# One decoder layer on one core: the order of loads, evictions and GpSimd's queue in the setup

## The chip, the cores and the metric

The kernel runs on one core of a Trainium2 chip. The core has five engines, each with its own instruction queue that it works through in order: TensorE (PE, with its weight loads PEld), VectorE (DVE), ScalarE (ACT), GpSimd (POOL) and SyncE (SP), which here issues nearly all DMAs. They are ordered among each other by semaphores only. The metric is device time in microseconds (us) of one execution; each kernel has several runs, and the median is compared.

## The reference

The input `x` is 8 sequences x 256 tokens x 256 features. The layer is

```
x = x + causal_attention(layernorm(x); Wq, Wk, Wv)              # one head, width 256
x = x + cross_attention(layernorm(x), ctx, mask; cWq..cWo, biases)   # 16 heads of 16, ctx: 8 x 77 x 256
x = x + shared_ffn(layernorm(x)) + top2_of_8_experts(layernorm(x))
```

with `layernorm(x) = (x - mean) / sqrt(var + eps)`, scores scaled by 1/sqrt(width), and scores of the second attention set to -1e9 where the mask is 0. The cross attention's weights multiply from the right transposed (`q @ Wq.T`), the first attention's don't.

## The kernel before

Precision first: fp32 operands of large products are split into a high and a low part (`hi` rounded to a shorter type, `lo` the rest). Each product is three matmuls (`product`, lines 291 to 293). So nearly every matmul result has two evictions: ScalarE copies the high part (line 579 is its `copy` helper), then VectorE or GpSimd subtracts to get the low part (VectorE's helper `sub` is line 883).

The 16 tiles of 128 tokens are handled as four pairs of sequences, four tiles each. The attention part is a software pipeline over the pairs: a setup for pair 0 written out by hand, a hardware loop of three passes (each ends one pair's cross attention and begins the next pair's self attention), and a tail that runs into the feed-forward part. Each engine's order in the setup is a hand-written list of helper calls, and it alone decides what runs before what on that engine.

The setup, by engine:

- SP issues, in this order: seven weights into `w_raw` (WQ, WK, WV, CWQ, CWK, CWV, CWO, 256 KB each, all counted on one semaphore `ld_w`), the context `ctx_raw` (`ld_ctx`), the first four token tiles (`ld_x0`), the mask and six small tensors (seven loads on one semaphore `ld_small`), the other twelve token tiles (`ld_x`), and three weights of the shared feed-forward part (`ld_s`). Later it moves the keys into `kb`, sends the values through a DRAM buffer (`v_stored`) into `vb`, and blanks two DRAM buffers of the routed experts.
- TensorE waits for all seven weights, transposes six of them (`transpose_weight`, all but WV), waits until they are evicted, transposes the context (`transpose_context(0..3)`), with `any_key` (a product that tells which mask rows have a key; it needs VectorE's `any_rep`) and `mixing_weight` (WQ times WK transposed, in plain fp32) between them, then the keys of the context and, at line 1465, the transposes of the first normalised tokens (`transpose_x1`). From there: `mixed`, `values`, self attention, and the query projection of the cross attention (`queries`).
- VectorE first waits for all of `ld_small`, makes the mask terms (`mask_add`, `mask_on`, `mask_any`, `any_rep`, and two index casts), and only then evicts transposed weights: two copies and the low parts of `cwqT` and `cwoT` (`w_lo` 2, for which `transpose_context(0)` waits). Then come the first layernorm statistics (`norm_stats`), the four context copies, `norm_apply`. Behind the setup of pair 0 it evicts the queries (`queries`), computes the statistics of the other twelve tiles at once (`norm_stats_ahead`, lines 959 to 966), and goes on to the row maxima of the cross attention scores (`shift`, line 1174) and sums (`sums`).
- ScalarE copies high parts, waits for all of `ld_small` once, behind the copies of the transposed weights, and computes the exponentials (`exps`, line 650).
- GpSimd raises variances to the power -1/2 (`rstd_of` for four, `rstd_ahead` for the twelve, line 445), blanks `kb` and `vb`, subtracts the low parts of the shared weights and of the queries (`queries_lo`, line 472), adds the output bias to x (`add_bias`, line 468) and multiplies the exponentials by the inverse sums (`normalise`, line 479). Its list around the change is

```
rstd_of(1)
blank_values()
rstd_ahead()
queries_lo(0, 0)
queries_lo(0, 1)
add_bias(0)
normalise(0, 0, 0)
```

The first scores of the cross attention (`scores(0, 0, 0)`, line 1532 and following) wait for both low parts of the queries (`q_lo`).

## Time and profile before

| what | value |
|---|---|
| median of three runs | 513.82 us (511.58 to 515.26) |
| profiled execution, its own time | 512.36 us |
| its span, first to last instruction | 510.6 us |
| mean granted TensorE clock | 0.90 |
| busy: PE / PEld / DVE / ACT / POOL | 78% / 69% / 61% / 41% / 35% |

The span is the part of the profiled execution that the trace covers; times in rows count from its start. Busy shares are means over the whole span. The granted clock is a share of 2.4 GHz: 1.00 is 2.4 GHz, 0.50 is 1.2 GHz. A row of a timeline merges neighbouring instructions of one line, with their count behind an x.

### The profile page before, as it was taken

To read this page: it belongs to the slowest core of one execution; us is meant where nothing else is said; L and a number is where in the kernel's file an instruction comes from. 1 tells how busy PE (TensorE), PEld (TensorE's weight loads), DVE (VectorE), ACT (ScalarE), POOL (GpSimd) and SP (SyncE) were. 2 spreads that over 40 slices of the span, in tenths; PEclk is the share of its full clock that TensorE was granted. 3 is DMA by queue.
4 is the path that set the end of the run, shared out by engine and by line. 5 is a ranking of instruction groups with operands and counts; after the bars stand their busy time and mean duration, and the time that the engine had idled before them with its cause. 6 is when DMAs were issued, how large, how long until landed. Compare 5 with 4: busy or idle time off the path is not lost.

```text
span 510.6 us, 8297 instructions
## 1 busy us (share of the span) xinstructions
PE 397.6 (78%) x2616; PEld 353.3 (69%) x2616; DVE 311.8 (61%) x705; ACT 211.5 (41%) x554; POOL 177.7 (35%) x160
## 2 busy tenths in 40 slices
PE   2599456867887887867668569695689999999786
PEld 2477345766776676766567368684689999998666
DVE  0567926686577666776773887349155555675652
ACT  1164225635644554645545315144054444443130
POOL 2054361125222352125411386725740004422720
PEclk9699859999999799999967669588789999999997
DMA  8801439610100101010420006200444445645331
GB/s 229 284 4 22 69 52 290 222 13 15 15 11 3 22 3 22 0 18 7 99 80 1 1 0 207 82 22 22 171 138 149 141 142 174 214 136 166 92 94 41
DMA packets 63105, 44.34 MB, mean 87 GB/s; under 512 B 30067, under 2 KB 59875, under 8 KB 63075
## 3 DMA queue, kind: packets, MB, share of 16 engines
q1 hardware_dynamic: 60003, 35.55, 25.1%
q0 software_dynamic: 3072, 8.39, 5.2%
q8 instruction: 18, 0.29, 0.2%
q14 instruction: 12, 0.10, 0.1%
HBM read 22.48 MB, written 20.19 MB: 84 GB/s over the span
## 4 chain that ended last, share of the span: by engine, by line
PE 52%; DVE 16%; POOL 10%; issue 10%; ACT 8%; SPq 2%; DMA 2%; DVEq 0%; POOLq 0%; ACTq 0%
PE psS L291 5%; PE psS L293 5%; PE psS L292 5%; ACT c_exp L650 4%; PE psO L291 4%; POOL c_prob L479 4%; PE psO L292 3%; PE psO L293 3%; PE psM L291 3%; PE psE L1546 3%; PE psE L291 2%; PE psM L292 2%; PE psM L293 2%; PE psE L292 2%; PE psE L293 2%
## 5 line engine op out<-in xcount | busy, mean ns | idle before, releaser
L479 POOL TENSOR_TENSOR c_prob<-c_exp,c_inv 128x616 f32<-128x616 f32 x32 | 43.1, 1371 | 134.5 <-DVE c_inv L1181 73.5
L650 ACT ACTIVATE c_exp<-psS,c_neg_max 128x77 f32<-128x77 f32 x256 | 57.7, 370 | 23.3 <-DVE c_neg_max L1174 22.2
L535 POOL DMA_INDIRECT y_back<-ys_dram,slot_i x32 | 31.7, 990 | 80.4 <-DMA ys_dram<-y_rows 63.8
L1546 PE MATMUL psE<-ident,c_prob 128*128 128x128 f32 x160 | 29.4, 302 | 30.3 <-DVE c_probT_lo L883 18.3
L883 DVE TENSOR_TENSOR c_probT_lo<-psE,c_probT_hi 128x512 fp32r<-128x512 f32 (+1 forms) x48 | 28.7, 598 | 29.5 <-ACT c_probT_hi L579 29.5
L1546 PEld LDWEIGHTS psE<-ident,c_prob 128*128 128x128 f32 x160 | 19.5, 150 | 37.3 <-DVE c_probT_lo L883 29.7
L579 ACT ACTIVATE c_probT_hi<-psE 128x512 fp32r<-128x512 f32 (+1 forms) x48 | 26.0, 543 | 39.8 <-PE psE L1546 39.6
L1532 PE MATMUL psS<-mask_add,ident_b 128*128 128x308 bf16 x64 | 21.7, 339 | 20.4 <-POOL qT_lo L472 12.7
L524 POOL DMA_INDIRECT xs_dram<-xn,slot_i x32 | 32.7, 1021 | 11.7 <-issue 8.3
L1179 DVE TENSOR_REDUCE c_sum<-c_exp 128x8 f32<-128x616 f32 x32 | 25.2, 788 | 11.8 <-ACT c_exp L650 11.8
L883 DVE TENSOR_TENSOR hT_lo<-psS,hT_hi 128x512 fp32r<-128x512 f32 x24 | 16.6, 691 | 25.6 <-ACT hT_hi L579 25.6
L291 PE MATMUL psS<-e_w_hi,xsT_lo 128*128 x96 | 29.8, 311 | 1.5 <-DVE xsT_lo L883 1.4
L579 ACT ACTIVATE xsT_hi<-psM 128x512 fp32r<-128x512 f32 x24 | 14.4, 600 | 39.7 <-PE psM L1636 39.7
L1174 DVE TENSOR_REDUCE c_neg_max<-psS 128x8 f32<-128x616 f32 x32 | 25.0, 789 | 9.4 <-PE psS L293 9.4
L291 PE MATMUL psS<-kb,qT_lo 128*128 128x308 f32 x64 | 29.2, 456 | 0.0
L293 PE MATMUL psS<-e_w_hi,xsT_hi 128*128 x96 | 27.4, 285 | 0.0
L292 PE MATMUL psS<-e_w_lo,xsT_hi 128*128 x96 | 27.3, 285 | 0.0
L291 PE MATMUL psS<-xf_hi,s_w_lo 128*128 128x512 f32 x64 | 26.1, 408 | 0.0
L292 PE MATMUL psS<-xf_lo,s_w_hi 128*128 128x512 f32 x64 | 26.0, 406 | 0.0
L293 PE MATMUL psS<-xf_hi,s_w_hi 128*128 128x512 f32 x64 | 26.0, 406 | 0.0
L1532 PEld LDWEIGHTS psS<-mask_add,ident_b 128*128 128x128 bf16 x64 | 6.7, 105 | 27.5 <-POOL qT_lo L472 11.1
L883 DVE TENSOR_TENSOR xsT_lo<-psM,xsT_hi 128x512 fp32r<-128x512 f32 x24 | 16.5, 689 | 14.1 <-ACT xsT_hi L579 14.1
(258 smaller groups left out, 1377.6 us busy)
## 6 DMA issues: line engine op xcount, KB each, us to landing
xs_dram<-xn SPq DMA_DIRECT2D x2, 3072.0 KB, 15.3
xs_rows<-xs_dram SPq DMA_DIRECT2D x24, 256.0 KB, 3.1
ys_dram<-y_rows SPq DMA_DIRECT2D x24, 256.0 KB, 2.2
e_w_lo<-in_L_ffn_ew SPq DMA_DIRECT2D x16, 256.0 KB, 5.1
x<-in_x SPq DMA_DIRECT2D x1, 1536.0 KB, 8.9
s_raw<-in_L_ffn_sw SPq DMA_DIRECT2D x3, 512.0 KB, 9.0
out_x<-x SPq DMA_DIRECT2D x3, 512.0 KB, 3.5
vb<-v_dram SPq DMA_DIRECT2D x64, 20.0 KB, 2.2
```

Source lines behind the costliest of these rows:

```text
L291: nc.tensor.matmul(out, ll, rh, start=start and n == 0, stop=False)
L292: nc.tensor.matmul(out, lh, rl, start=False, stop=False)
L293: last = nc.tensor.matmul(out, lh, rh, start=False, stop=stop and n == len(terms) - 1)
L479: g.tensor_tensor(c_prob[:, f, 0:KEYS, :].rearrange("p k h -> p h k"), c_exp[:, f, :, :], rep(c_inv[:, f, :], 2, [P, HT, KEYS]), ALU.mult) ...
L524: g.indirect_dma_start(out=xs_dram[h], out_offset=bass.IndirectOffsetOnAxis(ap=slot_i[:, h, k, at:at + 1], axis=0), in_=xn3[t // TP][:, t ...
L535: g.indirect_dma_start(out=y_back[:, t % ROWS_BACK, k, :], out_offset=None, in_=ys_dram[h], in_offset=bass.IndirectOffsetOnAxis(ap=slot_i[ ...
L579: return a.activation(out, in_, ACT.Copy, scale=scale)
L650: last = a.activation(c_exp[:, f, h, :], psS[:, 2 * f + h // HB, (h % HB) * KEYS:(h % HB) * KEYS + KEYS], ACT.Exp, bias=c_neg_max[:, f, h: ...
L883: return d.tensor_tensor(out, in0, in1, ALU.subtract)
L1179: d.reduce_sum(c_sum[:, f, :], c_exp[:, f, :, :], AX).then_inc(xs_sum, 1)
L1532: t_.matmul(out.rearrange("p (h k) -> p h k", k=KEYS), ident_b[:, :], rep(mask_add[:, t % 2, :], 1, [P, HB, KEYS]), start=True, stop=False)
L1546: last = t_.transpose(psE[:, (g - 4 * n) * P:(g - 4 * n + 1) * P], c_prob[:, f, c * KROWS:(c + 1) * KROWS, :].rearrange("p k h -> p (k h)" ...
```

## The change

- SP: each weight gets a semaphore of its own. WV moves from third place to behind the mask. The mask gets a semaphore of its own (`ld_mask`); the other six small loads keep `ld_small`.
- TensorE: the transposes wait for their weight alone. `mixing_weight` moves ahead of `transpose_context(2)`, and `any_key` behind it.
- VectorE: the weight evictions come first. The mask terms move behind `context_copy(1)`, wait for the mask alone, and now stand ahead of the first statistics. Context copies 2 and 3 stay behind those. Waits for the small loads stand ahead of the first `context_values_bias` and the first `queries`.
- ScalarE: the wait for the small loads moves behind `mixing_weight_hi` and `value_weight_hi`; the latter waits for WV.
- GpSimd: `queries_lo(0, 0)` and `(0, 1)` move ahead of `rstd_ahead()`.

No operation and no transfer is added or left out.

```diff
--- before.py
+++ after.py
@@ -223,7 +223,8 @@
                              for h in range(HALVES)] for w in "xy")
 
 
-        ld_w, ld_ctx, ld_small, ld_x0, ld_x = (sem(n) for n in ("ld_w", "ld_ctx", "ld_small", "ld_x0", "ld_x"))
+        ld_ctx, ld_mask, ld_small, ld_x0, ld_x = (sem(n) for n in ("ld_ctx", "ld_mask", "ld_small", "ld_x0", "ld_x"))
+        ld_w = [sem(f"ld_w{n}") for n in range(7)]
         ld_s = sem("ld_s")
         ld_e1, ld_e2 = ([sem(f"ld_{w}_{e}") for e in range(NE)] for w in ("e1", "e2"))
 
@@ -300,12 +301,13 @@
         def _(sp):
             def rows(w):
                 return w.rearrange("(t p) n -> p t n", p=P)
-            for n, w in ((WQ, Wq), (WK, Wk), (WV, Wv), (CWQ, cWq), (CWK, cWk), (CWV, cWv), (CWO, cWo)):
-                sp.dma_start(w_raw[:, n, :, :], rows(w)).then_inc(ld_w, 16)
+            for n, w in ((WQ, Wq), (WK, Wk), (CWQ, cWq), (CWK, cWk), (CWV, cWv), (CWO, cWo)):
+                sp.dma_start(w_raw[:, n, :, :], rows(w)).then_inc(ld_w[n], 16)
             sp.dma_start(ctx_raw[:, :, :], ctx_in.rearrange("b k d -> k b d")).then_inc(ld_ctx, 16)
             xr = x_in.rearrange("b (t p) d -> p (b t) d", p=P)
             sp.dma_start(x[:, 0:TP, :], xr[:, 0:TP, :]).then_inc(ld_x0, 16)
-            sp.dma_start(mask_i[:, :, :], mask_in[0, 0].rearrange("(t p) k -> p t k", p=P)).then_inc(ld_small, 16)
+            sp.dma_start(mask_i[:, :, :], mask_in[0, 0].rearrange("(t p) k -> p t k", p=P)).then_inc(ld_mask, 16)
+            sp.dma_start(w_raw[:, WV, :, :], rows(Wv)).then_inc(ld_w[WV], 16)
             sp.dma_start(bq_col[:, :], cbq.rearrange("(t p) -> p t", p=P), allow_slow_non_contiguous=True).then_inc(ld_small, 16)
             sp.dma_start(bk_col[:, :], cbk.rearrange("(t p) -> p t", p=P), allow_slow_non_contiguous=True).then_inc(ld_small, 16)
             sp.dma_start(bv_rep[:, :], cbv.partition_broadcast(P)).then_inc(ld_small, 16)
@@ -463,7 +465,7 @@
 
                 pool.wait_ge(xn_ready, nth(2, p, 1))
                 if isinstance(p, int) and p == 0:
-                    pool.wait_ge(ld_small, 16 * 7)
+                    pool.wait_ge(ld_small, 16 * 6)
                 xs = x[:, bass.ds(TP * p, TP), :]
                 g.tensor_tensor(xs, xs, rep(bo_rep[:, :], 1, [P, TP, D]), ALU.add).then_inc(bo_added, 1)
 
@@ -489,9 +491,9 @@
             shared_weight_lo(2)
             rstd_of(1)
             blank_values()
-            rstd_ahead()
             queries_lo(0, 0)
             queries_lo(0, 1)
+            rstd_ahead()
             add_bias(0)
             normalise(0, 0, 0)
             normalise(0, 0, 1)
@@ -587,13 +589,13 @@
             copy(wT[:, CWVT, :, :], psM[:, 0, :].rearrange("p (t n) -> p t n", t=DT)).then_inc(wT_copied, 1)
             act.wait_ge(wT_done, 6)
             copy(cwoT.hi[:, :, :], psM[:, 1, :].rearrange("p (t n) -> p t n", t=DT)).then_inc(w_hi, 1)
-            act.wait_ge(ld_small, 16 * 7)
 
             def mixing_weight_hi():
                 act.wait_ge(wqk_done, 1)
                 copy(wqk.hi[:, :, :], psE[:, :].rearrange("p (t n) -> p t n", t=DT), D ** -0.5).then_inc(w_hi, 1)
 
             def value_weight_hi():
+                act.wait_ge(ld_w[WV], 16)
                 copy(wv.hi[:, :, :], w_raw[:, WV, :, :]).then_inc(w_hi, 1)
 
             def context_keys_hi(j):
@@ -718,6 +720,7 @@
 
             mixing_weight_hi()
             value_weight_hi()
+            act.wait_ge(ld_small, 16 * 6)
             context_keys_hi(0)
             transposed_hi(0, 0)
             transposed_hi(0, 1)
@@ -883,17 +886,6 @@
                 return d.tensor_tensor(out, in0, in1, ALU.subtract)
 
 
-            dve.wait_ge(ld_small, 16 * 7)
-            d.tensor_scalar(mask_add[:, :, :], mask_i[:, :, :], 0.0, MASKED, ALU.is_equal, ALU.mult)
-            d.tensor_scalar(mask_on[:, :, :], mask_i[:, :, :], 0.0, None, ALU.not_equal).then_inc(setup_dve, 1)
-            dve.wait_ge(route_consts, 1)
-            d.tensor_copy(iota_ef[:, :], iota_e[:, :])
-            d.tensor_copy(iota_jf[:, :], iota_j[:, :])
-            dve.wait_ge(setup_dve, 1)
-            d.reduce_max(mask_any[:, :], mask_on[:, :, :], AX).then_inc(setup_dve, 1)
-            dve.wait_ge(setup_dve, 2)
-            d.tensor_copy(any_rep[:, :, :], rep(mask_any[:, :], 2, [P, QT, P])).then_inc(any_rep_set, 1)
-
             for n, w in enumerate((WQT, WKT)):
                 dve.wait_ge(wT_done, n + 1)
                 d.tensor_copy(wT[:, w, :, :], psS[:, n, :].rearrange("p (t n) -> p t n", t=DT)).then_inc(wT_copied, 1)
@@ -902,6 +894,18 @@
             dve.wait_ge(w_hi, 2)
             sub(cwoT.lo[:, :, :], psM[:, 1, :].rearrange("p (t n) -> p t n", t=DT), f32(cwoT.hi[:, :, :])).then_inc(w_lo, 1)
 
+            def mask_terms():
+                dve.wait_ge(ld_mask, 16)
+                d.tensor_scalar(mask_add[:, :, :], mask_i[:, :, :], 0.0, MASKED, ALU.is_equal, ALU.mult)
+                d.tensor_scalar(mask_on[:, :, :], mask_i[:, :, :], 0.0, None, ALU.not_equal).then_inc(setup_dve, 1)
+                dve.wait_ge(route_consts, 1)
+                d.tensor_copy(iota_ef[:, :], iota_e[:, :])
+                d.tensor_copy(iota_jf[:, :], iota_j[:, :])
+                dve.wait_ge(setup_dve, 1)
+                d.reduce_max(mask_any[:, :], mask_on[:, :, :], AX).then_inc(setup_dve, 1)
+                dve.wait_ge(setup_dve, 2)
+                d.tensor_copy(any_rep[:, :, :], rep(mask_any[:, :], 2, [P, QT, P])).then_inc(any_rep_set, 1)
+
             def mixing_weight_lo():
                 dve.wait_ge(w_hi, 3)
                 d.scalar_tensor_tensor(wqk.lo[:, :, :], psE[:, :].rearrange("p (t n) -> p t n", t=DT), D ** -0.5,
@@ -928,6 +932,8 @@
                 sub(kT[:, 1, m, at], k32[:, m, at], f32(kT[:, 0, m, at])).then_inc(k_lo, 1)
 
             def context_values_bias(j):
+                if j == 0:
+                    dve.wait_ge(ld_small, 16 * 6)
                 dve.wait_ge(v_done_c, j + 1)
                 d.tensor_tensor(v32[:, 2 * j:2 * j + 2, :], psS[0:KEYS, j, :].rearrange("p (b n) -> p b n", b=2),
                                 rep(bv_rep[0:KEYS, :], 1, [KEYS, 2, D]), ALU.add).then_inc(v_biased, 1)
@@ -1197,10 +1203,11 @@
                 xs = x[:, bass.ds(TP * p + 2 * b, 2), :]
                 d.tensor_tensor(xs, psO[:, :].rearrange("p (t n) -> p t n", t=2), xs, ALU.add).then_inc(xo_added, 1)
 
+            context_copy(0)
+            context_copy(1)
+            mask_terms()
             dve.wait_ge(ld_x0, 16)
             norm_stats(0, 0)
-            context_copy(0)
-            context_copy(1)
             context_copy(2)
             context_copy(3)
             norm_apply(0, 0)
@@ -1235,6 +1242,7 @@
             transposed_lo(1, 1)
             context_values_lo(2)
             context_values_lo(3)
+            dve.wait_ge(ld_small, 16 * 6)
             queries(0, 0)
             queries(0, 1)
             dve.wait_ge(ld_x, 16)
@@ -1410,10 +1418,11 @@
                         last = t_.transpose(out[:, i * D + o * P:i * D + o * P + P], w_raw[:, w, o, i * P:i * P + P], ident[:, :])
                 return last
             pe.wait_ge(consts, 1)
-            pe.wait_ge(ld_w, 16 * 7)
             for n, w in enumerate((WQ, WK, CWQ, CWK)):
+                pe.wait_ge(ld_w[w], 16)
                 transpose_weight(psS[:, n, :], w).then_inc(wT_done, 1)
             for n, w in enumerate((CWV, CWO)):
+                pe.wait_ge(ld_w[w], 16)
                 transpose_weight(psM[:, n, :], w).then_inc(wT_done, 1)
             pe.wait_ge(wT_copied, 4)
 
@@ -1674,9 +1683,9 @@
 
             transpose_context(0)
             transpose_context(1)
+            mixing_weight()
+            transpose_context(2)
             any_key()
-            transpose_context(2)
-            mixing_weight()
             transpose_context(3)
             context_keys(0)
             transpose_x1(0, 0)
```

## Rows read from the trace of the kernel before

**Rows 1.** Chain that ended last, 0 to 110 us: start us, us, what.
```profile
28.78 1.06 PE psM L1465 x8
...
58.10 6.30 issue
```

**Rows 2.** Timeline of the setup, 0 to 30 us: start us, us, engine, line, operation, [idle before, releaser].
```profile
4.87 1.11 SPq L307 DMA_DIRECT2D x<-in_x  x1
...
9.53 3.63 PE L1410 MATMUL psS<-ident,w_raw 128*128 128x128 f32 x16 [9.53 <-DMA w_raw<-in_L_xattn_Wo]
...
16.49 0.24 DVE L887 TENSOR_SCALAR mask_add<-mask_i 128x154 bf16<-128x154 int32 x1 [16.49 <-DMA r_raw<-in_L_ffn_router_w]
...
17.50 1.28 DVE L899 COPY wT<-psS 128x512 f32<-128x512 f32 x2
...
19.89 1.40 DVE L947 BATCH_NORM_STATS2 stats<-x 128x6 f32<-128x256 f32 x4
...
20.12 1.26 PE L1441 MATMUL psS<-ident,ctx_raw 77*128 77x77 f32 x8 [6.09 <-DVE cwoT_lo L883]
...
21.99 1.04 POOL L441 TENSOR_TENSOR rstd<-var_eps,neg_half 128x4 f32<-128x4 f32 x1 [17.55 <-DVE var_eps L955]
...
27.25 1.38 DVE L979 TENSOR_SCALAR xn<-x,mv,rstd 128x256 f32<-128x256 f32 x4
```

**Rows 3.** Loads by issue, 0 to 100 us: count, KB each, median us from issue to landing.
```profile
ctx_raw<-in_ctx SPq DMA_DIRECT2D x1, 616.0 KB
x<-in_x SPq DMA_DIRECT2D x1, 512.0 KB, 10.1
```

**Rows 4.** Timeline behind the setup, 44.6 to 72 us.
```profile
59.32 0.63 ACT L579 ACTIVATE qT_hi<-q 128x512 fp32r<-128x512 f32 x1 [0.75 <-DVE q L1165]
...
64.44 2.27 POOL L445 TENSOR_TENSOR rstd<-var_eps,neg_half 128x12 f32<-128x12 f32 x1 [6.33 <-DVE var_eps L966]
66.67 2.48 POOL L472 TENSOR_TENSOR qT_lo<-q,qT_hi 128x512 fp32r<-128x512 f32 x2
...
69.11 2.37 POOL L468 TENSOR_TENSOR x<-x,bo_rep 128x1024 f32<-128x1024 f32 x1
...
69.21 0.44 PE L1532 MATMUL psS<-mask_add,ident_b 128*128 128x308 bf16 x1 [10.71 <-POOL qT_lo L472]
...
71.51 0.80 DVE L1174 TENSOR_REDUCE c_neg_max<-psS 128x8 f32<-128x616 f32 x1 [7.15 <-PE psS L293]
```

**Rows 5.** Stretches: us, busy us and count of each engine, granted clock, DMA share, GB/s.
```profile
20.00:26.00 6.00, 5.88 (x24) 5.21 (x25) 3.08 (x13) 0.00 (x0) 1.04 (x1) 0.50 0.70 246
28.78:58.60 29.82, 27.50 (x160) 21.84 (x160) 21.57 (x52) 16.36 (x34) 16.72 (x6) 1.00 0.09 16
...
69.00:77.00 8.00, 7.07 (x27) 5.80 (x28) 3.19 (x5) 3.67 (x16) 3.79 (x3) 0.50 0.33 31
```

**Rows 6.** The tile s_raw, 0 to 60 us: its instructions, duration, first and last start.
```profile
L319 SPq DMA_DIRECT2D s_raw<-in_L_ffn_sw x3: 712/866/2626, 12.5 to 16.1; - x3
L579 ACT ACTIVATE s_w_hi<-s_raw x3: 1051/1051/1055, 33.9 to 38.4; 128x1024 fp32r<-128x1024 f32 x3
...
DMA to landing us min/median/max: 8.5/9.0/9.7
```

**Rows 7.** Timeline, 75 to 82 us: GpSimd and ScalarE behind the first scores.
```profile
75.43 1.32 POOL L479 TENSOR_TENSOR c_prob<-c_exp,c_inv 128x616 f32<-128x616 f32 x1 [3.95 <-DVE c_inv L1181]
...
78.05 3.57 ACT L650 ACTIVATE c_exp<-psS,c_neg_max 128x77 f32<-128x77 f32 x16 [1.77 <-DVE c_neg_max L1174]
```

**Rows 8.** Timeline of SyncE's queue, 55 to 112 us.
```profile
67.01 10.43 SPq L338 DMA_DIRECT2D vb<-v_dram  x16
```

**Rows 9.** Timeline, 248 to 256 us, VectorE and GpSimd at once.
```profile
251.51 1.39 DVE L947 BATCH_NORM_STATS2 stats<-x 128x6 f32<-128x256 f32 x4
...
252.24 2.56 POOL L479 TENSOR_TENSOR c_prob<-c_exp,c_inv 128x616 f32<-128x616 f32 x2 [7.00 <-PE psE L1546]
```

**Rows 10.** Timeline of VectorE, 55 to 112 us, beside a GpSimd product.
```profile
109.00 2.35 DVE L979 TENSOR_SCALAR xn<-x,mv,rstd 128x256 f32 x4 [0.40 <-POOL rstd L441]
```


## Prediction, made before the change was run

> **What bounds the kernel now.** I read the chain that ended last first. From 28.78 us, where TensorE takes up the first normalised tokens, it runs through matmuls and their evictions with hardly a gap; then GpSimd's blanking of `vb` ends at 58.10 and 6.30 us follow in which the chain shows nothing [rows 1]. So two stretches can be shortened: the setup ahead of 28.78, and what follows 58.10.
>
> The timeline of the setup shows why it takes so long. TensorE starts at 9.53, when the last of seven weights lands, though all are waited for together. VectorE does nothing until 16.49, when the last small load (the router weight) lands; the mask terms take it to 17.50, and only then does it evict the transposed weights, four operations up to 19.89. TensorE waits 6.09 us for the last of them, and transposes the context from 20.12 [rows 2]. The load of `ctx_raw` is not what it waits for: 616 KB, issued just ahead of the first tokens, which land 10.1 us after their issue at 4.87, so at 15.0 [rows 2, 3].
>
> After 58.10 the blame in the chain is easily misread. GpSimd is idle 6.33 us until VectorE has the twelve variances, then raises them to a power (2.27 us, from 64.44), and only at 66.67 takes up the low parts of the queries, whose high parts ScalarE had finished at 59.95 (59.32 + 0.63). The scores need them, so VectorE gets its first scores at 71.51, after 7.15 us of idleness [rows 4]. That is a queue in the wrong order, not work. Neither stretch is bound by an engine: TensorE runs at a granted clock of 0.50 (1.2 GHz) from 20 to 26 and from 69 to 77, for want of earlier work [rows 5].
>
> **The change, part by part. Setup.** The value weight leaves the front of SP's queue for a place behind the mask. Between the last weight (9.53) and the first tokens (15.0) the queue lands 616 + 512 = 1128 KB, 206 KB per us [rows 2, 3], so one weight of 256 KB (128 partitions x 2 x 256 fp32) less takes 1.2 us at most off what is behind it; I take 1.1. The last weight then lands at 8.4, the tokens at 13.9. The context, at its share of the bytes, landed at 9.53 + 5.5 x 616/1128 = 12.5, so now at 11.4. No row shows the mask's landing: it can't be before the tokens ahead of it (13.9) nor, since just as many bytes go ahead of the router weight as before, after 16.5 [rows 2]. I take 14.5, near the first end, since it is 77 KB right behind them.
>
> With weights transposed as they land, the evictions run ahead of 8.4 but for the last: its four transposes, ScalarE's copy, VectorE's subtraction (0.6 each, four such operations in 17.50 to 19.89) [rows 2] end by 10.5. So the context's landing at 11.4 now starts TensorE, and two chains decide when the tokens can be transposed:
> - The context: from 20.12 TensorE works without a pause on context transposes, the mixing product and `any_key`, and norm_apply starts at 27.25 behind the last context copy, 7.13 us later; the token transposes start 1.53 after that [rows 1, 2]. 11.4 + 7.13 + 1.53 = 20.1. I leave the clock at 0.50 there, as before [rows 5]. `any_key`, moved behind the mixing product, finds the mask terms done (15.5).
> - The mask: 14.5 + 1.0 (mask terms, 16.49 to 17.50) + 2.1 (first statistics until GpSimd starts, 19.89 to 21.99) + 1.1 (power, with its wake-up) + 1.53 = 20.2.
>
> I take 20.3, a gain of 28.78 - 20.3 = 8.5 us. Its ends: a mask at 13.9 with the context a little earlier gives 19.7 (9.1 us); a mask at 16.5 gives 22.2 (6.6 us); a context that lands only with the tokens at 13.9 gives 22.6 (6.2 us).
>
> What else hides: the moved value weight lands ahead of the router weight's 16.5, and ScalarE wants it after the mixing product at about 18. The wait for the small loads (now six) moves on ScalarE to just ahead of the first key bias, past 18; on VectorE ahead of the first value bias, well behind the token transposes, with the query evictions behind it; on GpSimd it stands only ahead of `add_bias`. All find it met at 16.5, price nothing. One cover is thin: ScalarE's first copy of the shared weights, with the second mixed eviction queued behind it, waits for three loads, the last issued at 16.1 and landing 8.5 to 9.7 us later (24.6 to 25.8); it ran at 33.9 and would now run at 25.4 [rows 6]. Price 0 to 0.5 us; I take nothing.
>
> **GpSimd's order.** From 28.78 to 58.60 TensorE is busy 27.50 of 29.82 us at a clock of 1.00 [rows 5], dependent on nothing that stays behind, so this stretch moves as a block by 8.5. `vb` is then blank at 49.6, the second high part ready at 51.45, and its low part (2.48 us for two) ends at 52.7; scores start there, against 69.21 - 8.5 = 60.7. Another wait takes its place: VectorE has the twelve statistics ahead of the first `shift`, up to 64.4 - 8.5 = 55.9. The first score half needs about 2.3 us even at half clock (69.2 to 71.51), so it is ready at 55.0; VectorE is late, by 0.9. First `shift` at 56.0, against 71.51: 15.5 us, of which 15.5 - 8.5 = 7.0 are due to the new order [rows 4].
>
> From there the exps and sums of VectorE and ScalarE decide, so they keep their distance. GpSimd has less cover than before: power 55.9 to 58.2, `add_bias` (2.37) to 60.6, and the first normalise, which started at 75.43 on VectorE's inverse after 3.95 us of idleness [rows 4, 7], is wanted at 59.9 and starts 0.7 late. Its reader, the third exps, waits for VectorE's third `shift` anyway (ScalarE took it up at 78.05 [rows 7], now 62.5), and it ends at 61.9. That costs nothing, with 0.6 us to spare.
>
> SP's queue moves by 8.5 only, 7 less than the loop. `v_stored`, for which both VectorE and ScalarE wait ahead of the loop, came at 67.01, now at 58.5, wanted at 62 to 66. It is covered [rows 8]. The second pair's keys, behind it in SP's queue, are wanted only at the end of the loop's first pass.
>
> **Sum.** 8.5 + 7.0 = 15.5 us. The profiled execution took 512.36, which gives 496.9. It lies 1.46 below the median of 513.82, so for the median I say 513.8 - 15.5 = 498.3.
>
> **Two engines side by side.** The low parts now run on GpSimd while VectorE does statistics. Rows: four statistics took 1.39 us with GpSimd's products starting inside them, and those took 1.28 each (2.56 for two) [rows 9]; but four `norm_apply` operations took 2.35 beside a product [rows 10], against 1.38 alone [rows 2]. So statistics seem free, normalisations not. The Trainium skill (SBUF — State Buffer, "Who interferes with whom") says that VectorE and GpSimd share one pair of ports as an exclusive lock, and that a VectorE instruction with at most one SBUF input, outside the two-port modes, keeps off it. By that, with `tensor_scalar` in such a mode, the trace agrees with it on both rows; if statistics took the pair, the third rival below would hold.
>
> **Rivals.**
> 1. The clock stays at 0.50 into the loop. For: TensorE's gap ahead of the scores shrinks from 10.71 us to about 2.7 (50.0 to 52.7) [rows 4], but may still be enough. Before, the half clock lasted through 69 to 77 with 7.07 us of busy TensorE [rows 5], hidden behind VectorE and ScalarE. Were such a spell to fall on the loop's dense matmuls, it would cost up to half of that, 3.5 us: 501.8.
> 2. Slower than before: the pieces of early work never lift the clock, and the block from 20.3 to 50 runs at 0.50. Each busy us of it then costs up to another; 27.50 are there [rows 5], so it turns to a loss from the point where 15.5 of them are doubled on the chain, and with all of them gives 498.3 + 27.5 = 525.8. Against: before, the clock was back at 1.00 by 28.78 after a block of the same matmuls as the one now at 11.4 to 18.
> 3. The statistics block GpSimd. The low parts end 2.48 after 55.9, at 58.4, the first scores 2.3 later at 60.7: the second gain falls from 7.0 to 2.3, the time to 503. Against: rows 8.
> 4. The setup doesn't gain as it says, because the first tokens and the mask land as late as before (15.0 and 16.5): 6.6 + 7.0 less 15.5 is 1.9 worse, 500.2; if the shared weights' loads (25.8) then hold ScalarE too, 500.7.
>
> **How the numbers follow.** The forecast, 498.3 with its loads within the bounds: 0.60. Rival 4: 0.15. Rival 1: 0.13. Rival 3: 0.06. Rival 2: 0.02. The other 0.04 is a wait that I have not seen, within 1% of before. The low end: setup at 9.1 gives 497.7, and single runs lie 2.2 below the median: 495. The high end takes in rivals 1, 3 and 4 with a little of the spread of the runs above the median (1.4): 504.5. What lies outside is the rest of rival 2, the unseen wait and a tail. About 1% is what a measurement of this kernel can tell from no change: faster by over 1% 0.94, within 0.04, slower 0.02.
>
> **What would show it.** In the changed profile: first weight transposes at about 4 and the last by 9.5; context transposes at 11 to 12; mask terms at about 14.5, waiting on the mask; token transposes at 20 to 21; query low parts ending at 52 to 53, ahead of the power; first `shift` at about 56, right behind the variances, and VectorE not idle ahead of it; the loop 15 to 16 us earlier. I am wrong if the token transposes come after 22.6, if the low parts wait for the statistics to end, or if the first loop pass takes over 2 us more than before, by its granted clock.

## The result: faster by 2.9%

| | before | after |
|---|---|---|
| median (4 runs each) | 512.79 us (511.58 to 515.26) | 499.14 us (494.47 to 501.24) |
| profiled execution | 512.36 us | 499.29 us |
| its span | 510.6 us | 497.5 us |
| mean granted TensorE clock | 0.900 | 0.911 |

The ratio of the times is 0.971, with a 95% interval of 0.967 to 0.975. By the medians 13.65 us went, by the spans 13.1; the forecast was 15.5 off, and 498.3 us.

The timeline of the setup in the changed kernel answers to [rows 2] (start us, us, engine, line, operation, and in brackets the idle time ahead with its releaser). The lines are shifted by some: 1418 are the weight transposes, 1450 the context's, 1474 the tokens'.

```profile
3.88 1.94 PE L1418 MATMUL psS<-ident,w_raw 128*128 128x128 f32 x8 [3.88 <-DMA w_raw<-in_L_attn_Wq]
...
9.95 0.80 PE L1418 MATMUL psM<-ident,w_raw 128*128 128x128 f32 x4 [0.58 <-DMA w_raw<-in_L_xattn_Wo]
...
13.33 0.93 PE L1450 MATMUL psS<-ident,ctx_raw 77*128 77x77 f32 x8 [2.58 <-DMA ctx_raw<-in_ctx]
...
14.79 0.24 DVE L899 TENSOR_SCALAR mask_add<-mask_i 128x154 bf16<-128x154 int32 x1
...
15.80 1.40 DVE L953 BATCH_NORM_STATS2 stats<-x 128x6 f32<-128x256 f32 x4
...
17.91 1.04 POOL L443 TENSOR_TENSOR rstd<-var_eps,neg_half 128x4 f32<-128x4 f32 x1 [13.47 <-DVE var_eps L961]
...
18.99 1.38 DVE L985 TENSOR_SCALAR xn<-x,mv,rstd 128x256 f32<-128x256 f32 x4
...
20.52 1.06 PE L1474 MATMUL psM<-ident,xn 128*128 128x128 f32 x8
```

TensorE begins at 3.88 with the first weight, where it began at 9.53 with all. The context transposes wait for the context's load itself, no longer for VectorE, and the first tokens are transposed at 20.52 where they were at 28.78 [rows 1]: 8.26 us earlier.

The timeline behind the setup answers to [rows 4]:

```profile
47.25 0.50 PE L292 MATMUL psM<-xnT_hi,cwqT_lo 128*128 128x512 f32 x1 [1.90 <-DVE xnT_lo L886]
...
49.07 0.63 PE L294 MATMUL psM<-xnT_hi,cwqT_hi 128*128 128x512 f32 x1
...
51.29 1.27 POOL L474 TENSOR_TENSOR qT_lo<-q,qT_hi 128x512 fp32r<-128x512 f32 x1 [1.41 <-ACT qT_hi L581]
...
52.57 4.00 DVE L965 BATCH_NORM_STATS2 stats<-x 128x6 f32<-128x256 f32 x12
...
53.39 1.26 POOL L474 TENSOR_TENSOR qT_lo<-q,qT_hi 128x512 fp32r<-128x512 f32 x1 [0.82 <-ACT qT_hi L581]
54.71 0.44 PE L1541 MATMUL psS<-mask_add,ident_b 128*128 128x308 bf16 x1 [2.85 <-POOL qT_lo L474]
...
57.55 0.17 DVE L972 TENSOR_SCALAR var_eps<-mv 128x12 f32<-128x12 f32 x1
...
57.63 0.79 DVE L1180 TENSOR_REDUCE c_neg_max<-psS 128x8 f32<-128x616 f32 x1
57.80 2.27 POOL L447 TENSOR_TENSOR rstd<-var_eps,neg_half 128x12 f32<-128x12 f32 x1 [3.15 <-DVE var_eps L972]
...
62.37 2.56 POOL L481 TENSOR_TENSOR c_prob<-c_exp,c_inv 128x616 f32<-128x616 f32 x2
```

The low parts are finished at 53.39 + 1.26 = 54.65, ahead of the power. The first `shift` (line 1180) comes at 57.63, where it was at 71.51: 13.88 us earlier, and no longer after idleness but right behind the variances. The matmuls of the query projection show something new: they begin at the old pace (0.50, then 0.40), the next eight, from 47.82, take 0.60 to 0.63 each, and only the last two are back at 0.42 and 0.40.

The stretches say why (us; busy us and count of PE, PEld, DVE, ACT, POOL; granted clock; DMA share; GB/s):

```profile
14.00:16.00 2.00, 2.00 (x8) 1.64 (x7) 1.95 (x9) 0.00 (x0) 0.00 (x0) 0.50 0.73 182
16.00:18.00 2.00, 2.00 (x13) 1.66 (x12) 1.92 (x11) 0.46 (x1) 0.09 (x1) 0.72 1.02 359
...
47.00:51.00 4.00, 3.75 (x10) 2.99 (x11) 2.15 (x4) 0.41 (x1) 2.89 (x1) 0.60 0.40 51
58.00:66.00 8.00, 3.30 (x21) 2.37 (x19) 6.07 (x12) 5.40 (x25) 6.93 (x4) 0.93 0.26 25
66.00:70.00 4.00, 3.11 (x12) 2.50 (x12) 0.20 (x2) 2.33 (x10) 0.00 (x0) 0.50 0.36 34
```

The granted clock falls towards 0.50 (1.2 GHz) at 47 to 51, in the query projection. The first scores still run at 0.50, as before; by 58 to 66 it is back (0.93), and it falls once more at 66 to 70 and stays at 0.50 to about 75. Before, [rows 5] showed 1.00 through the query projection, and 0.50 only at 69 to 77, up to 6.4 us behind the first `shift`.

To follow the time through the loop, take in each of its passes the first `c_prob` product of the third tile (`normalise(i, 2, 0)`), which GpSimd starts after more than 11 us of idleness, behind the transposes of line 1555. They are equal points in every kernel. Below, "the first pass" is the distance from the first `shift` to the first of these points, a later pass the distance from one point to the next, and the stage behind them the distance from the third point to the same product behind the loop. GpSimd's timeline after:

```profile
92.06 1.44 POOL L481 TENSOR_TENSOR c_prob<-c_exp,c_inv 128x616 f32<-128x616 f32 x1 [11.55 <-PE psE L1555]
...
147.21 1.38 POOL L481 TENSOR_TENSOR c_prob<-c_exp,c_inv 128x616 f32<-128x616 f32 x1 [11.53 <-PE psE L1555]
...
202.34 1.38 POOL L481 TENSOR_TENSOR c_prob<-c_exp,c_inv 128x616 f32<-128x616 f32 x1 [11.54 <-PE psE L1555]
```

and before:

```profile
102.57 1.40 POOL L479 TENSOR_TENSOR c_prob<-c_exp,c_inv 128x616 f32<-128x616 f32 x1 [11.57 <-PE psE L1546]
...
157.73 1.40 POOL L479 TENSOR_TENSOR c_prob<-c_exp,c_inv 128x616 f32<-128x616 f32 x1 [11.54 <-PE psE L1546]
...
214.53 1.40 POOL L479 TENSOR_TENSOR c_prob<-c_exp,c_inv 128x616 f32<-128x616 f32 x1 [11.54 <-PE psE L1546]
```

From the first `shift` to the first of these points it is 102.57 - 71.51 = 31.06 us before and 92.06 - 57.63 = 34.43 after: the first pass is 3.37 longer. The passes after it took 55.16 and 56.80 before, 55.15 and 55.13 after. So the 13.1 us of the span are made up as follows: 8.26 from the setup, 5.62 from there to the first `shift`, 3.37 lost in the first pass, and 2.59 that came back behind the first point (510.6 - 102.57 = 408.03 against 497.5 - 92.06 = 405.44). The last of these has no part of the change near it: 1.67 of it lies between the second and the third point (56.80 against 55.13), 0.91 behind the loop (258.36 from the product behind it, at 252.24, to the end, against 257.45 from 240.05). The table behind the experiments takes it up.

### The profile page after: what moved, and what is told of

It reads as the page before. It is cut to its first block, busy times and chain, and to the rows that moved or that the text cites. A ratio compares the mean times of both kernels' runs of the same rounds, so it can differ in the third digit from the quotient of the medians.

```text
span 497.5 us, 8299 instructions
## 1 busy us (share of the span) xinstructions
PE 398.5 (80%) x2616; PEld 353.0 (71%) x2616; DVE 315.0 (63%) x705; ACT 211.8 (43%) x554; POOL 177.6 (36%) x160
## 4 chain that ended last, share of the span: by engine, by line
PE 53%; DVE 18%; ACT 9%; issue 8%; POOL 8%; DMA 3%; SPq 1%; DVEq 0%; POOLq 0%; ACTq 0%
PE psS L292 5%; PE psS L294 5%; PE psS L293 5%; ACT c_exp L652 4%; PE psO L292 4%; PE psO L294 3%; PE psO L293 3%; POOL c_prob L481 3%; PE psM L292 3%; PE psE L1555 3%; PE psM L294 3%; PE psM L293 2%; PE psE L292 2%; PE psE L293 2%; PE psE L294 2%
## 5 line engine op out<-in xcount | busy, mean ns | idle before, releaser
L886 DVE TENSOR_TENSOR c_probT_lo<-psE,c_probT_hi 128x512 fp32r<-128x512 f32 (+1 forms) x48 | 29.7, 619 | 30.5 <-ACT c_probT_hi L581 30.5
L1541 PE MATMUL psS<-mask_add,ident_b 128*128 128x308 bf16 x64 | 21.5, 336 | 15.0 <-ACT c_exp L652 10.2
L886 DVE TENSOR_TENSOR xsT_lo<-psM,xsT_hi 128x512 fp32r<-128x512 f32 x24 | 16.5, 689 | 14.0 <-ACT xsT_hi L581 14.0
L292 PE MATMUL psO<-c_probT_hi,vb 128*128 128x256 f32 x80 | 24.0, 300 | 0.8 <-DVE c_probT_lo L886 0.8
```

What stands on the lines that cost most here:

```text
L292: nc.tensor.matmul(out, ll, rh, start=start and n == 0, stop=False)
L886: return d.tensor_tensor(out, in0, in1, ALU.subtract)
```

## The experiments

The leading theory: two independent gains, in the setup and in GpSimd's order, less what the clock takes where it falls. The rivals are that the gains overlap, that another part of the change (the single waits, the mask's place) carries the setup, and that the fall of the clock is an accident of one execution. All profiles are of single executions. The medians of the kernel before, beside these runs, were 512.39 us (GpSimd's order alone, the setup alone, all six weights, matmuls in the waits), 513.45 (mask first, the changed kernel again, spread, both) and 513.33 (value weight third, later start).

**GpSimd's order alone**, on the kernel before:

```diff
             blank_values()
-            rstd_ahead()
             queries_lo(0, 0)
             queries_lo(0, 1)
+            rstd_ahead()
             add_bias(0)
```

> The kernel before with GpSimd's order alone changed. Theory (two gains that add, each with its own place): token transposes stay at 28.8, the low parts of the queries end at about 61.2 instead of 69.15, the first shift follows the twelve statistics at about 64.4 instead of 71.51: 7 us earlier, so about 505.8 against 512.8, up to 509 if TensorE's clock falls at the loop's start as it did in the changed kernel. Rival (the order of GpSimd was worth little, the setup gave all): no more than 2 us, 511 to 513.

Measured: 506.20 us (504.47 to 507.4), ratio 0.988 (0.982 to 0.993). GpSimd's and VectorE's rows behind the setup:

```profile
57.94 2.65 POOL L472 TENSOR_TENSOR qT_lo<-q,qT_hi 128x512 fp32r<-128x512 f32 x2 [0.57 <-ACT qT_hi L579]
...
63.55 1.58 DVE L1174 TENSOR_REDUCE c_neg_max<-psS 128x8 f32<-128x616 f32 x2
63.73 2.27 POOL L445 TENSOR_TENSOR rstd<-var_eps,neg_half 128x12 f32<-128x12 f32 x1 [3.14 <-DVE var_eps L966]
```

The first `shift` is 71.51 - 63.55 = 7.96 earlier. Of this 0.76 is not the edit's: the tokens were transposed at 28.02 in this execution, against 28.78. That leaves 7.2 where 7.0 were forecast. The query projection ran at the full clock here, and the low parts did not wait for the statistics.

**The setup alone**: the changed kernel with GpSimd's old order.

```diff
             blank_values()
+            rstd_ahead()
             queries_lo(0, 0)
             queries_lo(0, 1)
-            rstd_ahead()
             add_bias(0)
```

> The changed kernel with GpSimd's old order. Theory: token transposes at about 20.5 (8.3 us earlier), and all that follows moves as a block, the wait for the power of the twelve variances included: first shift at about 63.3 instead of 71.51, time about 504.5. Rival (the setup's gain is waited away behind it, and GpSimd's order gave all): 510 to 513.

Measured: 507.16 us (502.6 to 509.42), ratio 0.986 (0.979 to 0.993).

```profile
57.44 2.27 POOL L447 TENSOR_TENSOR rstd<-var_eps,neg_half 128x12 f32<-128x12 f32 x1 [7.91 <-DVE var_eps L972]
59.67 2.48 POOL L474 TENSOR_TENSOR qT_lo<-q,qT_hi 128x512 fp32r<-128x512 f32 x2
...
64.50 0.80 DVE L1180 TENSOR_REDUCE c_neg_max<-psS 128x8 f32<-128x616 f32 x1 [7.15 <-PE psS L294]
```

The token transposes came at 20.13, 8.65 earlier than before, but the first `shift` only 7.01 earlier: the query projection was at the half clock again, which took nearly all of the other 1.64. VectorE's old idleness of 7.15 us is back. By the medians, in the same series, the two parts give 6.2 and 5.2, together 11.4, and both at once 13.65. With intervals of some 3 us on each this doesn't tell "they add" from a small overlap. The traces come nearer: at the first `shift` the two alone are worth 7.2 and 7.01, together 14.2, and both at once 13.88.

**All six weights waited for together again**, everything else as changed:

```diff
-            for n, w in enumerate((WQ, WK, CWQ, CWK)):
+            for w in (WQ, WK, CWQ, CWK, CWV, CWO):
                 pe.wait_ge(ld_w[w], 16)
+            for n, w in enumerate((WQ, WK, CWQ, CWK)):
                 transpose_weight(psS[:, n, :], w).then_inc(wT_done, 1)
             for n, w in enumerate((CWV, CWO)):
-                pe.wait_ge(ld_w[w], 16)
                 transpose_weight(psM[:, n, :], w).then_inc(wT_done, 1)
```

> The changed kernel, but TensorE waits for all six weights before it transposes the first. Theory (weights waited for one by one are worth what lies between the last weight's landing and the context's): transposes from 10 to 14.7, last eviction at about 16, context transposes there instead of at 13.33, token transposes at 23 to 24: 2.5 to 3.5 us later than in the changed kernel, about 502. Rival (the context's and the mask's landing bound the setup anyway): token transposes at 20.5, time 499.

Measured: 500.67 us (498.82 to 502.48), ratio 0.977 (0.971 to 0.983). TensorE's timeline:

```profile
9.40 3.65 PE L1418 MATMUL psS<-ident,w_raw 128*128 128x128 f32 x16 [9.40 <-DMA w_raw<-in_L_xattn_Wo]
...
15.89 0.72 PE L1450 MATMUL psS<-ident,ctx_raw 77*128 77x77 f32 x8 [1.51 <-DVE cwoT_lo L886]
...
22.89 1.07 PE L1474 MATMUL psM<-ident,xn 128*128 128x128 f32 x8 [0.57 <-DVE xn L985]
...
49.57 0.50 PE L292 MATMUL psM<-xnT_hi,cwqT_lo 128*128 128x512 f32 x1 [1.90 <-DVE xnT_lo L886]
...
51.08 0.39 PE L292 MATMUL psM<-xnT_hi,cwqT_lo 128*128 128x512 f32 x1
```

The context waits for VectorE's evictions again, and the tokens are 22.89 - 20.52 = 2.37 later than with single waits. But after the same wait of 1.90 us the query projection keeps its 0.39 us, and the first pass takes 89.35 - 58.40 = 30.95 us (the first `shift` is at 58.40). Here too the clock fell in that pass, to 0.58 in 61 to 65, but was 1.00 from 65 on. So this kernel is ahead by 2.7 us at the first point, 89.35 against 92.06, and ends level: 497.6 against 497.5.

**The mask terms first**, as they were, the waits and the queue's new order kept:

```diff
+            mask_terms()
             for n, w in enumerate((WQT, WKT)):
                 dve.wait_ge(wT_done, n + 1)
...
             context_copy(1)
-            mask_terms()
```

> The changed kernel, but with the mask terms ahead of the weight evictions on VectorE as before (waiting for the mask alone). Theory (in the kernel before the evictions stood in the queue behind a late load): evictions begin at 15 to 16, the last low part ends 2.4 us later, context transposes at 16 to 18.3 instead of 11.2 to 13.3, token transposes 3.5 to 5.5 us after those of the changed kernel (23 to 26), time 502.5 to 504.5. Rival (the mask must be there by then anyway, so the order is free): 499.

Measured: 504.32 us (503.96 to 508.66), ratio 0.984 (0.977 to 0.991). VectorE and TensorE in its setup:

```profile
15.31 0.24 DVE L891 TENSOR_SCALAR mask_add<-mask_i 128x154 bf16<-128x154 int32 x1 [15.31 <-DMA mask_i<-in_mask_1x1xSxS_if]
...
18.94 1.26 PE L1451 MATMUL psS<-ident,ctx_raw 77*128 77x77 f32 x8 [8.34 <-DVE cwoT_lo L886]
...
26.11 1.06 PE L1475 MATMUL psM<-ident,xn 128*128 128x128 f32 x8
```

Most of the old delay returns: the tokens come at 26.11, 5.59 of the 8.26 us later than with the evictions first. About half a microsecond of that is a later mask in this execution (15.31 against 14.79). The largest piece of the setup's gain is thus the order on VectorE; TensorE's single waits without it start early and then stand idle 8.34 us. Of the 2.67 us of gain that are left here, 1.18 lie ahead of the mask terms: they wait for the mask alone and begin at 15.31, against 16.49 with all small loads waited for [rows 2]. The mask's own semaphore, the exchange of `mixing_weight` and `any_key` and ScalarE's later wait were not run by themselves.

**The value weight in third place again**, with its own semaphore:

```diff
-            for n, w in ((WQ, Wq), (WK, Wk), (CWQ, cWq), ...
+            for n, w in ((WQ, Wq), (WK, Wk), (WV, Wv), (CWQ, cWq), ...
...
-            sp.dma_start(w_raw[:, WV, :, :], rows(Wv)).then_inc(ld_w[WV], 16)
```

> The changed kernel with the value weight back in third place of SP's queue. Theory of the forecast (bytes ahead in the queue set the landing): last weight, context, tokens and mask land 1.1 us later, token transposes at 21.5 to 22, time 0.5 to 1.5 us above the changed kernel, 500 to 501.5. Rival (landings differ by 1 to 2 us from execution to execution whatever the order, and one weight of 256 KB is not seen): last weight within 9 to 10 as in the changed kernel, token transposes at 20 to 21, time 499 to 500.

Measured: 500.97 us (499.4 to 502.44), ratio 0.978 (0.975 to 0.981). Its loads (count, KB each, us from issue to landing):

```profile
x<-in_x SPq DMA_DIRECT2D x1, 512.0 KB, 9.0
...
mask_i<-in_mask_1x1xSxS_if SPq DMA_DIRECT2D x1, 77.0 KB, 8.9
```

and those of the changed kernel, which answer to [rows 3]:

```profile
x<-in_x SPq DMA_DIRECT2D x1, 512.0 KB, 10.2
...
mask_i<-in_mask_1x1xSxS_if SPq DMA_DIRECT2D x1, 77.0 KB, 9.5
```

With 256 KB more ahead of them the tokens landed no later; in this pair of executions both loads were shorter, and the token transposes came at 19.98 against 20.52. A price of 1.1 us per weight does not show; the scatter between executions covers it. The medians (500.97 against 499.14 and, below, 500.22 for the changed kernel) leave room for anything from nothing to about 1.8 us. This one is not settled by time.

**The changed kernel once more**, with no edit, to see whether the clock falls at the same places.

> The changed kernel once more, unaltered. In its first profile TensorE's clock fell to 0.50 inside the query projection (first shift 1.6 us later than it could be) and again in the first loop pass (3.4 us), and the context landed at 13.24. Theory (the clock's fall and the loads' landing are drawn anew in each execution; the order of the kernel allows 15.5 us and more): this profile differs in at least one of the three, the distance from the first shift to the first product of the second half (57.63 to 92.06 before) is then 31 instead of 34.4, time 495 to 501. Rival (the change itself puts the clock down there): the same two stretches at the same clock, 499 to 500.

Measured: 500.22 us (498.71 to 503.64), ratio 0.975 (0.968 to 0.982). The tokens came at 21.12, the queries at 47.87, and the fall recurred in both: matmuls of 0.63 from 49.04, and a first pass of 92.69 - 58.25 = 34.44 us. That it was an accident of one execution falls.

**A later start**: SP's first load waits for GpSimd's constants.

```diff
             def rows(w):
                 return w.rearrange("(t p) n -> p t n", p=P)
+            sp.wait_ge(consts, 1)
             for n, w in ((WQ, Wq), (WK, Wk), (CWQ, cWq), ...
```

> The changed kernel with SP's first load held back until GpSimd has made its constants, about 2.1 us into the run; nothing else differs. In all profiles TensorE waits 1.90 us ahead of the queries; the clock fell behind this wait in the changed kernel (twice), in the one with GpSimd's old order and in two more, and did not in the kernel before nor where six weights were waited for together, 2.4 us later. Theory (it is the moment of the wait, not its length or the order of the kernel, that decides): token transposes 2 us later (22 to 23), no fall of the clock in the queries, first loop pass 31 us from the first shift instead of 34.4; of the 2.1 us at least as much comes back, time 497 to 500. Rival (the order of the changed kernel puts the clock down whenever it starts): everything 2.1 us later, 501.5 to 502.5.

Measured: 502.66 us (499.63 to 504.01), ratio 0.979 (0.974 to 0.983). TensorE's timeline in the query projection:

```profile
50.88 0.50 PE L292 MATMUL psM<-xnT_hi,cwqT_lo 128*128 128x512 f32 x1 [1.91 <-DVE xnT_lo L887]
...
51.44 0.55 PE L294 MATMUL psM<-xnT_hi,cwqT_hi 128*128 128x512 f32 x1
51.79 0.63 PE L292 MATMUL psM<-xnT_hi,cwqT_lo 128*128 128x512 f32 x1
```

The queries begin 1.3 later than in the kernel that waits for all six weights, and the clock falls all the same. The first `shift` is at 61.26 and the first point at 95.70, 34.44 apart, as in the two profiles of the changed kernel. The kernel moved back as a block by 3.6 to 3.7 us (weights issued 2 us later, tokens landing a further 1.0 later after their issue), its falls included. So the fall goes along with the work; it is not tied to the time since the start.

**Matmuls into the waits**: 32 products of the identity with itself, whose result nothing reads, where TensorE waits.

```diff
+            def spin(n):
+                for _ in range(n):
+                    t_.matmul(psE[:, 0:P], ident[:, :], ident[:, :], start=True, stop=True)
...
             transpose_x(1, 1)
+            spin(5)
             queries(0, 0)
             queries(0, 1)
+            spin(10)
             scores(0, 0, 0)
             scores(0, 0, 1)
+            spin(8)
             scores(0, 1, 0)
             scores(0, 1, 1)
+            spin(9)
             with pe.Fori(0, PAIRS - 1) as i:
```

> The changed kernel with 32 idle-time matmuls of the identity with itself, into an accumulator that nobody reads then, in TensorE's waits ahead of the queries (5), the first scores (10), the third score half (8) and the loop (9). In the changed kernel the granted clock was 0.82 in 44 to 50 us and 0.80 in 65 to 90, against 1.00 in both stretches of the kernel before. Theory (the part of the forecast that is missing went to TensorE's clock in the waits that the change made shorter but more frequent): clock 1.00 through the queries and the first loop pass, first shift about 1.5 us earlier (56), first loop pass about 3 us shorter, time 494 to 496 against 499.1. Rival (the missing time is not the clock's, or added matmuls only hold TensorE up): 499 to 501.

Measured: 496.15 us (493.87 to 500.52), ratio 0.969 (0.962 to 0.977). Its stretches, the same as those shown of the changed kernel:

```profile
47.00:51.00 4.00, 3.84 (x28) 3.38 (x26) 3.11 (x8) 1.26 (x2) 3.37 (x3) 1.00 0.76 121
...
66.00:70.00 4.00, 2.82 (x22) 2.47 (x22) 1.86 (x3) 1.96 (x4) 0.00 (x0) 1.00 0.74 221
```

The clock stays at 1.00, and the first pass takes 85.43 - 54.38 = 31.05 us. VectorE's and GpSimd's lists are those of the changed kernel, so it was the clock, and not their queues, that made the pass longer. It also shows that the kernel before lost nothing by its half clock at 69 to 77: its first pass of 31.06 is that of a clock at 1.00. What a fall costs hangs on where in the pass it lies. The profile also happens to show a fast set of loads (tokens transposed at 18.28), and with it the cover that the prediction called thin is gone:

```profile
24.27 1.06 ACT L581 ACTIVATE s_w_hi<-s_raw 128x1024 fp32r<-128x1024 f32 x1 [0.82 <-DMA s_raw<-in_L_ffn_sw]
```

ScalarE waits 0.82 us for the shared weights, where the prediction allowed 0 to 0.5.

**The statistics spread** over VectorE's waits, since they were the new bound, and the first copy of the shared weights one place later:

```diff
             mixed_lo(0, 0)
+            stats_ahead(2)
             mixed_lo(0, 1)
+            stats_ahead(2)
...
             queries(0, 0)
+            stats_ahead(1)
             queries(0, 1)
-            dve.wait_ge(ld_x, 16)
             norm_stats_ahead()
```

> The changed kernel with the twelve statistics spread one or two at a time into VectorE's waits between 26 and 51 us (its waits there are 0.5 to 1 us, one operation 0.33), and ScalarE's first copy of a shared weight one place later, behind the second mixed eviction. Theory (behind the new order of GpSimd, VectorE's twelve statistics are the next bound of the first shift): VectorE is through with the variances 4 us earlier, the first shift follows the first score half instead: 1 to 2 us earlier than in the changed kernel, 497.5. Rival (the statistics then lie on the chain of the self attention, each costing its 0.33 us): 500 to 503.

Measured: 498.63 us (497.11 to 500.12), ratio 0.970 (0.964 to 0.976). VectorE's timeline:

```profile
57.13 0.80 DVE L1188 TENSOR_REDUCE c_neg_max<-psS 128x8 f32<-128x616 f32 x1 [2.33 <-PE psS L294]
```

The first `shift` is only 0.5 earlier than 57.63. It no longer waits for the variances but, for 2.33 us, for scores made at the half clock. One bound hid another right behind it.

**Both**: the spread statistics and the matmuls in the waits, the edits as above.

> The spread statistics together with the idle-time matmuls of the earlier experiment. Theory (both gains add, and the scores run at full clock): query low parts end about 33 us after the token transposes, first shift 1.2 us after the low parts instead of 3, first loop pass at clock 1.00; 492.5 to 494.5. Rival (one of the two covers the other): 496.

Measured: 496.38 us (495.1 to 496.75), ratio 0.965 (0.960 to 0.971). The first `shift` is at 53.22, and the first two points are these:

```profile
83.92 1.41 POOL L481 TENSOR_TENSOR c_prob<-c_exp,c_inv 128x616 f32<-128x616 f32 x1 [11.53 <-PE psE L1574]
...
140.64 1.43 POOL L481 TENSOR_TENSOR c_prob<-c_exp,c_inv 128x616 f32<-128x616 f32 x1 [11.55 <-PE psE L1574]
```

At the first point this kernel is 92.06 - 83.92 = 8.14 us ahead of the changed one, at the end of the span 2.5 (495.0 against 497.5): 5.6 us are given back later. This version and the one with the matmuls alone have the lowest medians, over 3% under the kernel before; their lead of about 3 us on the changed kernel is not shown, as the intervals of the ratios overlap (0.962 to 0.977 and 0.960 to 0.971 against 0.967 to 0.975).

**Where the gain goes later.** The same three distances from every profile (us, worked out from the rows of line 1180's first `shift`, of the first point and of the span):

| kernel | first shift | to first point | from there to the end |
|---|---|---|---|
| before | 71.51 | 31.06 | 408.0 |
| changed | 57.63 | 34.43 | 405.4 |
| changed, again | 58.25 | 34.44 | 405.8 |
| later start | 61.26 | 34.44 | 405.5 |
| GpSimd's order alone | 63.55 | 31.00 | 408.2 |
| all six weights together | 58.40 | 30.95 | 408.3 |
| mask terms first | 63.24 | 30.97 | 408.6 |
| value weight third | 56.94 | 32.35 | 408.3 |
| statistics spread | 57.13 | 32.11 | 408.5 |
| matmuls in the waits | 54.38 | 31.05 | 407.9 |
| setup alone | 64.50 | 31.09 | 412.1 |
| both (spread, matmuls) | 53.22 | 30.70 | 411.1 |

The last column doesn't look like noise: the program that ran three times, once shifted, gives 405.4 to 405.8; seven others, with one profile each, 407.9 to 408.6. In the loop the steps have one size: the later passes take 55.1 or 56.7 to 56.8 us, the stage behind them 37.7 or 39.3. At a clock of 1.00 it was the shorter time in each of those looked at, and in the longer ones the clock was 0.91 to 0.97. A fall need not cost, though: the changed kernel's pass from 92.06 to 147.21 had 0.97 and took 55.15, where one of 0.97 in the last row's kernel took 56.72. The stage in the changed kernel,

```profile
202.34:240.05 37.71, 27.63 (x194) 23.66 (x195) 27.85 (x59) 19.24 (x68) 14.10 (x11) 1.00 0.14 19
```

and in the one that waits for all six weights:

```profile
199.59:238.92 39.33, 30.72 (x194) 26.01 (x195) 27.94 (x59) 19.18 (x68) 14.12 (x11) 0.91 0.13 17
```

The same instructions, 1.62 us apart, at clocks of 1.00 and 0.91. The changed kernel pays 3.4 us in its first pass and has no such step in the later passes or that stage; before, the first pass was clean, and one step lay between the second and third points (157.73 to 214.53, 56.80 us at a clock of 0.94). Each kernel that loses less than 3.4 us in the first pass has a step later on, the last row two. (The setup alone has one, and 4 to 5 us more behind the loop, which were not followed.) So in these profiles a fall that is gone from the first pass is made up for in part by one elsewhere. Why, these runs don't tell.

## Why the time was met, and which steps were not

- **The setup, 8.5 us forecast, 8.26 measured.** Of the two chains, the mask's came as read: mask terms at 14.79 against 14.5, then 1.01 to the statistics (15.80), 2.11 to the power (17.91), 1.08 to `norm_apply` (18.99) and 1.53 to the transposes, 20.52 against 20.2. This chain alone gives the setup its end. The context's chain ended at the same time (its last copy at 18.99 to 19.05), but by two misses that cancel. The last weight landed at 9.95, not 8.4; the context's transposes began at 13.33, not 11.4; the tokens landed at 4.36 + 10.2 = 14.56, not 13.9. The step that failed is "one weight of 256 KB [...] less takes 1.2 us at most off what is behind it; I take 1.1": the loads after the removed one landed 0.4 us earlier at the tokens and 0.4 later at the last weight, and with the weight back in its place they were no later. Rival 4 was so half true: the first tokens landed nearly as late as before (14.56 against 15.0), the mask not as late as the 16.5 that it names. The other miss is "I leave the clock at 0.50 there": it rose within 16 to 18 (0.72), and context to `norm_apply` took 18.99 - 13.33 = 5.66 us in place of 7.13 (1.47 less). That two chains met at 20.5, and that the context's two misses had nearly one size, was luck.
- **GpSimd's order, 7.0 forecast, 5.62 measured.** By itself it gave 7.2. In the changed kernel the query projection ran at the half clock. Eight steps from one of its twelve matmuls to the next took 0.40 to 0.43 us in place of 0.23, some 1.6 us in all. The low parts so ended at 54.65, not 52.7, and the first `shift` came at 57.63, not 56.0. "From 28.78 to 58.60 ... this stretch moves as a block" is the step that failed here: its clock did not move with it.
- **The new bound** was VectorE's twelve statistics, as forecast: the `shift` follows the variances without a pause. The scores were ready only 0.5 us ahead of it, as the run with the statistics spread shows; the forecast said 0.9.
- **Statistics beside GpSimd** cost nothing: twelve took 4.00 us (0.33 each, against 1.40 for four in [rows 2]) with a subtraction of 1.26 us inside them; the one ahead of them took 1.27. Rival 3 is refuted (the row that spoke against it stood in [rows 9], not in the [rows 8] that it names). The Trainium skill (SBUF — State Buffer, "Who interferes with whom") says that a VectorE instruction with at most one SBUF input, outside the two-port modes, does not contend with GpSimd; this row agrees.
- **GpSimd's first product, behind the later power,** cost nothing either, as forecast: the power came behind the low parts, and the first `c_prob` at 62.37 stands 4.74 behind the first `shift`; before it stood 3.92 behind (75.43 - 71.51), so it is 0.8 late against the forecast of 0.7, and with the clock at 1.00 the first pass is no longer for it (31.05 with the matmuls in the waits, 31.06 before).
- **The clock in the loop.** "From there the exps and sums of VectorE and ScalarE decide, so they keep their distance" is the step that failed: the first pass was 3.37 us longer. One of the prediction's own signs of being wrong was met, "the first loop pass takes over 2 us more than before, by its granted clock", and the loop came 13.88 us earlier at its first `shift` and 10.51 at the first point, not 15 to 16. Rival 1, given 0.13, has the right place and nearly the price (3.5), but not the course: the clock did not stay at 0.50 into the loop, it was 1.00 from 60 to 64 and fell again. That the sum still came out near the forecast is due to the 2.59 us that came back later, which the prediction did not have. Without them the median would have been some 501.7 (499.14 + 2.59): inside the range, but 3.4 us above the forecast. To that extent the near hit is luck.
- **Slower than before** (rival 2) did not come near: the block from 20.5 to 47 ran at 1.00.

So the two mechanisms and their places were as forecast, and each of them by itself had nearly its size (8.65 and 7.2 where alone). The time was met, 498.3 against 499.14, but the forecast had no term for the clock's falls in the query projection (some 1.6 us) and in the first pass (3.4), nor for what came back behind it (2.6), and the term of the loads was mis-sized. By the spans the gain is 13.1 us and by the medians 13.65, where the sum said 15.5; that the time still lies within 0.9 us of the forecast is also due to the kernel before, whose median with a fourth run is 512.79 and not the 513.82 that the forecast starts from.

## What to carry to other kernels

When several loads are waited for by one count, look first at what the engine behind the wait would do with the first of them, and at which engine its results then queue: here the single waits were worth 2.4 us at the first tokens, and the order on VectorE behind them 5.6, by one profile each. By the medians only the second shows (504.32 against 499.14 and 500.22; the first 500.67). Keep a ledger at equal points of the program, not only at its end: with both later edits a lead of 8.14 us at the first point was worth 2.5 at the end, and 3.2 of what went lie in two longer steps of the loop and the stage behind it (56.72 and 39.31 against 55.15 and 37.71), where the clock had fallen. And price the removal of one queued load by its scatter between executions before counting on its bytes.

## What the hardware showed that was not expected

- The clock fell at nearly the same places in all three profiles of the changed kernel's order, and one small edit far ahead changed them. After the same wait of 1.9 to 2.0 us ahead of the query projection, it fell in all seven profiles in which TensorE took up the weights one by one (from 3.88, or from 5.92 with the later start) and had no matmuls added; it fell in none of the three in which it began with all of them at about 9.5 (before, GpSimd's order alone, all six together). The edit back to one wait for all six weights was enough to remove it. So the fall goes along with how TensorE took up the weights, some 40 us earlier, across a stretch at 1.00 in both kinds (20.5 to 47 in the changed kernel, 22.9 to 49.5 with all six together). By what way, no run here shows; all that lies between moves along with that edit too.
- 32 identity matmuls in the waits from the query projection to the loop held the clock at 1.00 up to the first point in both kernels that had them (54.38 to 85.43 and 53.22 to 83.92).
- Loads that are queued alike landed some 2 us apart between executions of nearly the same program: the context's transposes, released by its load, began at 13.33, 13.38, 12.96 (setup alone), 13.35 (statistics spread) and, in the two runs with matmuls added behind them, 11.94 and 11.19.
